# Issuing the last four row scatters of the routing in one run, ahead of a block's adds

### Which function is being tuned?

```python
x = x + xattn(layernorm(x), ctx_1024, W_q, b_q, W_k, b_k, W_v, b_v, W_out, b_out)   # 16 heads of 16

xf = layernorm(x).reshape(-1, 256)
logits = xf @ Wr + br
topk_val, topk_idx = top_k(logits, 2)
scores = softmax(topk_val)
h = einsum('nd,edh->enh', xf, W1) + b1[:, None, :]
a, g = split(h, 2, axis=-1)
out_e = einsum('enh,ehd->end', silu(a) * g, W2) + b2[:, None, :]
out = sum(take_along_axis(out_e, topk_idx) * scores)
x = x + out
```

### What was edited?

The scatters of tiles 60 to 63 are issued at the end of GpSimd's slot 69, which stands between the adds of block 2 and those of block 3. Before, each of them stood behind the adds of a block: tile 60 behind block 3, 61 behind block 4, 62 behind block 5, 63 behind block 6. The wait for the last group's routing moves with them. The number of instructions stays as it is.

```diff
@@ -1490,6 +1490,12 @@
                     G.tensor_tensor(cl[:], cT[:], ch[:].bitcast(F32), ALU.subtract).then_inc(s_cl, 1)
                 if t % 2 == 1 and real(t + 11):
                     rstd1(t + 11)
+                if t == NB + GB + 1:
+
+                    pool.wait_ge(s_route, NB // GB)
+                    for b in range(NB - GB, NB):
+                        scatter(b)
+
 
             def expert_slot(i, u):
                 for t in range(ET):
@@ -1522,12 +1528,7 @@
             for k in range(GB - 1):
                 expert_slot(k // U, k % U)
                 slot(NB + 3 + k)
-            for b in range(NB - GB, NB):
-                k = GB - 1 + b - (NB - GB)
-                expert_slot(k // U, k % U)
-                pool.wait_ge(s_route, NB // GB)
-                scatter(b)
-            turns(pool, expert_slot, 2 * GB - 1)
+            turns(pool, expert_slot, GB - 1)
             pool.wait_ge(s_add, 16 * ET * NT)
```

### What does the profiler show before the change?

One profiled execution on the slowest core, in us unless ns is written; L12 is line 12 of the kernel. 1 busy time (PEld: TensorE's weight loads), 2 busy tenths in 40 slices (PEclk: granted clock), 3 DMA queues, 4 the chain that ended last, 5 costly groups with the idle time before them and its releaser, 6 DMA issues. The chain is left out here.

```text
span 1197.4 us, 38337 instructions
## 1 busy us (share of the span) xinstructions
PE 1152.2 (96%) x12539; PEld 1033.5 (86%) x12540; DVE 1001.4 (84%) x2946; ACT 808.6 (68%) x1642; POOL 637.2 (53%) x736
## 2 busy tenths in 40 slices
PE   5999999999999999879999999999999999999996
PEld 4677777777777777659999999999999999999996
DVE  6789999999999999888887888888888888888883
ACT  5677777777777775658666766766766666766662
POOL 6346766777766666584654434334334434434344
PEclk9999999999999999889999999999999999999998
DMA  5122333333333334536787766666666766666753
GB/s 188 39 69 92 111 111 111 105 105 105 107 111 111 107 107 137 189 125 214 191 225 214 190 169 179 184 169 177 183 171 179 182 170 178 183 170 178 182 127 36
DMA packets 107679, 176.01 MB, mean 147 GB/s; under 512 B 14176, under 2 KB 82976, under 8 KB 107424
## 3 DMA queue, kind: packets, MB, share of 16 engines
q1 hardware_dynamic: 73472, 130.45, 34.7%
q0 software_dynamic: 26592, 36.46, 15.7%
q10 hardware_dynamic: 7488, 7.47, 1.9%
HBM read 126.21 MB, written 47.60 MB: 145 GB/s over the span
## 5 line engine op out<-in xcount | busy, mean ns | idle before, releaser
L1501 POOL DMA_INDIRECT out_rows<-y_gated,block_tokens x142 | 261.5, 1842 | 360.6 <-DMA out_rows<-y_gated,block_tokens 269.2
L583 PE MATMUL bank<-block_T_hi,w_hi 128*128 128x256 f32 x1136 | 326.4, 287 | 4.2 <-DVE block_T_lo L1222 4.2
L585 PE MATMUL bank<-block_T_hi,w_lo 128*128 128x256 f32 x1136 | 319.7, 281 | 0.0
L584 PE MATMUL bank<-block_T_lo,w_hi 128*128 128x256 f32 x1136 | 319.4, 281 | 0.0
L583 PEld LDWEIGHTS bank<-block_T_hi,w_hi 128*128 128x128 f32 x1136 | 216.1, 190 | 5.7 <-DVE block_T_lo L1222 5.6
L584 PEld LDWEIGHTS bank<-block_T_lo,w_hi 128*128 128x128 f32 x1136 | 216.2, 190 | 0.0
L585 PEld LDWEIGHTS bank<-block_T_hi,w_lo 128*128 128x128 f32 x1136 | 215.8, 190 | 0.0
L1232 DVE SCALAR_TENSOR_TENSOR act<-bank,block_b,silu_a 128x256 f32<-128x256 f32 x284 | 124.3, 479 | 77.2 <-ACT silu_a L818 45.9
L837 ACT ACTIVATE act_hi<-act 128x512 fp32r<-128x512 f32 x142 | 89.8, 633 | 137.1 <-DVE act L1232 135.6
L702 ACT ACTIVATE probs_T<-bank 128x512 f32<-128x512 f32 x256 | 132.2, 602 | 64.8 <-PE bank L439 64.8
L1205 DVE TENSOR_TENSOR w_lo<-w_raw,w_hi 128x1024 fp32r<-128x1024 f32 x142 | 167.2, 1219 | 5.1 <-ACT w_hi L803 4.8
(11 more groups left out here) (176 smaller groups left out, 2505.4 us busy)
## 6 DMA issues: line engine op xcount, KB each, us to landing
w_raw<-in_L_ffn_W SPq DMA_DIRECT2D x142, 512.0 KB, 5.6
block_rows<-routed_rows SPq DMA_DIRECT2D x71, 272.0 KB, 4.7
x_in<-in_x SPq DMA_DIRECT2D x64, 128.0 KB, 2.4
ctx_T<-in_ctx SPq DMA_DIRECT2D x16, 512.0 KB, 4.2
x_res<-in_x SPq DMA_DIRECT2D x64, 128.0 KB, 2.6
out_rows<-x SPq DMA_DIRECT2D x64, 128.0 KB, 2.4
w_lo<-in_L_ffn_W ACTq DMA_DIRECT2D x8, 512.0 KB, 4.4
out_rows<-y_gated,block_tokens POOLq DMA_INDIRECT x142, 6.1
```

The lines of the kernel that those rows point to most:

```text
L583: mm(dst, w1h[k][:, c, at:at + P], xh[:, k, c, :], start=(c == 0), stop=False)
L584: mm(dst, w1h[k][:, c, at:at + P], xl[:, k, c, :], start=False, stop=False)
L585: last = mm(dst, w1l[k][:, c, at:at + P], xh[:, k, c, :], start=False, stop=(c == KC - 1))
L1501: nc.gpsimd.indirect_dma_start(out=out[:, :], out_offset=bass.IndirectOffsetOnAxis(ap=tk[:, u % U, t:t + 1], axis=0), in_=yg[:, u % 2, t, ...
```

### What were the times without the change?

| | |
|---|---|
| median of 3 runs | 1199.93 us (1199.18 to 1201.40) |
| profiled execution | 1199.18 us, span 1197.4 us |
| mean granted TensorE clock | 0.99 |
| TensorE busy | 1152.2 us (96%) |
| VectorE busy | 1001.4 us (84%) |
| ScalarE busy | 808.6 us (68%) |
| GpSimd busy | 637.2 us (53%) |
| DMA traffic | 176.01 MB, mean 147 GB/s |

### What was expected?

In blocks 3 to 8 VectorE and TensorE were taken as close together, with GpSimd's chain of adds behind VectorE. A 3.8 us stall less 1.0 us gave 2.8 us on 1199.9, so 1202.7 us, range 1199.8 to 1205.5.

### What happened to the run time?

Run time went up by 0.52%.

| | before | after |
|---|---|---|
| median | 1200.75 us (1199.18 to 1202.13) | 1207.90 us (1205.39 to 1212.38) |
| profiled execution | 1199.18 us, span 1197.4 us | 1208.97 us, span 1207.1 us |
| GpSimd busy | 637.2 us | 628.5 us |

The ratio is 1.0052, with a 95% interval of 1.0038 to 1.0066: the change costs about 6.2 us. It rests on more executions than the seven of each kernel in the table, whose medians lie 7.2 us apart; the median of all 24 of the changed kernel is 1207.2 us.

What follows compares the result with a forecast made beforehand.

Steps and rivals of the forecast that it cites:

- The wait, predicted at 3.8 us: Block 3's adds begin 7.6 us late, so VectorE stalls some 3.8 us at block_tokens, nearly all reaching TensorE.
- The give-back, predicted at 1.0 us: Behind the stall, about 1 us comes back through less transfer traffic after 600 us and waits that the delay hides.
- From block 4 on the chain catches up, and stalls nobody: GpSimd's chain of adds, without scatters from block 4 on, makes up its delay and makes no engine wait.
- The rival in the prediction: Behind 600 us: scatters between adds cost TensorE 3.3 us; all gone, stall hidden: 1196.6 us; faster by over 0.2%: chance 0.07.

### Why the direction was right and the size was wrong

The change costs 6.2 us (ratio 1.0052, 1.0038 to 1.0066); 2.8 us were predicted, as a wait of 3.8 us less 1.0 us given back, with a range up to 1205.5 us, and the median is 1207.9 us. The step that failed is what follows the wait: not 1.0 us came back, but 2.0 us more were lost, and in the profile of a kernel with filler matmuls, which kept TensorE's clock up, that loss was gone.

**The main cause.** GpSimd issues a block's adds only when those of the block before have landed, and VectorE reuses the buffers that these adds read. Eight scatters in one run, 1.0 to 1.5 us each with 0.3 us between, put block 3's adds off by 8.2 us, and VectorE, which had 3.8 us in hand, stands for 4.58 us at block_tokens; TensorE waits 4.1 us, and 2.6 us of the 6.2 go with the half clock behind that. That it is the landing, and not the scatters, is shown: with spare buffers that put VectorE's waits off, and the same eight scatters in one run, the kernel kept pace within 0.1 us up to block 12 with a kernel that has the same buffers and the scatters between the adds, and lost 9.7 us only where the spare buffers ended and VectorE waited 11.8 us for adds. And with three tiles in the run instead of four VectorE waited for no adds, and the kernel took 1200.85 us against 1200.45 us.

**The wait, predicted at 3.8 us: nearly right.** The chain was read from the trace as it turned out: no wait for the routing, scatters at 1.3 us each, late adds, wait at block_tokens. The adds began 0.6 us later than reckoned, as two of the scatters took 1.4 to 1.5 us, and landed 0.2 to 0.3 us more slowly. The step in the profile is 4.2 us. Nearly all of it reached TensorE, as forecast.

**The give-back, predicted at 1.0 us: this step failed, for want of a term.** The prediction let 1 us come back behind the wait, for less transfer traffic and hidden waits, and had no term for TensorE's clock. In the trace TensorE is idle for 4.1 us, its granted clock is 0.50 for 6.8 us, and two more us are lost by block 13. With 32 matmuls that compute nothing in the idle time the clock stayed at 1.00, VectorE's wait stayed (4.8 us), and the loss of 4.4 us at block 7 shrank to 3.6 by block 13. So in the profile 2.6 us go with the half clock (6.2 - 3.6). Of the give-back 0.8 us is seen at most, and even that is doubtful: spare buffers with the scatters left where they were gain 0.6 us over the same blocks, and against that kernel the loss of the one with fillers shrinks by 0.3 us only. This split is from one profiled execution of each; the timed runs of the kernel with the fillers (1205.87 us, ratio to the kernel before 1.0038 to 1.0070) are too wide to confirm it. The size is plausible by the trace: TensorE worked through 6.2 us of the time at half clock, which takes at most 3.1 us more than at full clock. The Trainium skill, page "TensorE: Matmul & The Clock Gate", section "Terms", gives the penalty as about the throttled time times (1 - K/N), where K/N is the share of the full clock; for 6.8 us at half clock that is 3.4 us, an estimate, against the 2.6 us of the traces.

**"From block 4 on the chain catches up, and stalls nobody": it stalled nobody in the change, but the chain worked off only a short lag by itself.** In the change VectorE waited for no adds after block 3's. With three tiles in the run block 3's adds were 5.2 us late, block 5's 0.9 us and block 6's no more, and VectorE waited nowhere. With four tiles and VectorE's waits put off, the lag of 7.7 us at block 3 was still 7.7 us at block 9 and 11.5 us at block 12. In the change VectorE stood still, the loads of the next block came later, and block 5's adds came 6.4 us behind block 4's (614.28 - 607.84) instead of 10. That would explain why spare buffers for the token numbers and for the results of two blocks made things worse (1212.3 us) and not better: without VectorE's stall the lag lasted until the buffers ended.

**Why a long lag stays** is only argued, from when the adds meet the loads. Here are the issues of the W1 loads of the same block, first with three tiles in the run, then with four and the waits put off:

```profile
599.25 1.47 SPq L327 DMA_DIRECT2D w_raw<-in_L_ffn_W  x2
598.22 1.46 SPq L344 DMA_DIRECT2D w_raw<-in_L_ffn_W  x2
```

With three tiles block 3's second add began at 596.45 us, 2.8 us ahead of these loads, and block 4's adds followed 4.5 us after it. With four it began at 598.44 us, 0.2 us behind them, and 7.7 us passed; the next one began 0.4 us behind its loads, and 8.3 us passed. In the change, behind VectorE's stall, block 4's second add began 4.7 us ahead of the next W1 loads, and 4.6 us passed. An add that meets the loads lands late, and the next block's adds then meet the next loads. The Trainium skill, page "DMA: Bandwidth & Descriptors", section "Issuing engines are not separate DMA queues", says that DMAs started by any engine run on the same 16 DMA engines and interleave; the spread of 4.5 to 8.3 us fits this, but no run moved the loads alone.

**The rival in the prediction** was that the stretch behind 600 us is slow because of the scatters between the adds, and would gain up to 3.3 us. The traces speak against it: with the same spare buffers TensorE waited there 2.6 us for block_T_lo without scatters between the adds and 2.7 us with them. Two and three tiles moved gave 0.7 and 0.3 us in the profile, about the 0.6 us that came with the spare buffers alone, and nothing that the timed runs resolve.

### What carries over to other kernels?

Short work that fills the gaps of a chain (here 2.6 us of scatters in a wait for a landing) is free there and not free as one block: before gathering it, read how long the chain may slip before its reader wants it, as the sum has a threshold there. Three tiles cost nothing that the runs resolve, four cost 6 us. If the sum says that TensorE will idle for some microseconds, add a term for its clock. And before counting on a chain to catch up, or on more buffers to hide a lag, look at how long its period is with the lag in place: here 6.4 and 7.5 us behind a lag of 5.2 us, but 9.6 to 10.2 us behind one of 7.7 us, about as long as a block of the consumer (9.4 to 10.5 us). Then buffers only put the bill off.

### What did the runs show of the hardware?

- In this kernel an indirect add of 128 rows landed later when it was issued with the W1 loads: the time from the start of a block's second add to the next block's adds ran from 4.5 us (2.8 us ahead of the loads) to 8.3 us (0.4 us behind them) for the same instructions.
- Around 4.1 us without a matmul TensorE's granted clock fell to 0.50, for 6.8 us; with filler matmuls in the gap it stayed at 1.00. With the waits for adds put off, the same 6.8 us at 0.50 went with a gap of 5.2 us; with eight token buffers alone a gap of 2.6 us left the clock at 1.00, and a later one of 2.2 us came with 3.4 us at 0.50.
- Ten scatters in a row took 0.96 to 1.46 us each with 0.3 us between, most of them 0.96 us and two over 1.4 us. A run of eight slowed no other engine: with spare buffers the kernel kept pace within 0.1 us.
